# TensorE's order in a tile's second half: where the wide projections stand between new state, attention and the products with the state

### What is the reference?

```python
def _gla_scan(q, k, v, g):                     # per sequence and head
    S0 = jnp.zeros((q.shape[-1], v.shape[-1]), q.dtype)
    def step(S, inp):
        qt, kt, vt, gt = inp
        S = jnp.exp(gt)[:, None] * S + kt[:, None] * vt[None, :]
        return (S, qt @ S)
    return jax.lax.scan(step, S0, (q, k, v, g))[1]

# H = 4 heads, HK = 64, HV = 128
q = (x @ Wq) * HK ** -0.5;  k = x @ Wk;  v = x @ Wv
g = log_sigmoid(x @ gk_w1 @ gk_w2 + gk_b) / 16
o = _gla_scan(q, k, v, g)                      # vmapped
o = o * rsqrt(mean(o * o) + EPS) * rms_w
attn = (o * silu(x @ Wg)) @ Wo
x = _layernorm(x + attn)

h = silu(tlin(x, w1)) * tlin(x, w2)            # hidden size 1024
h = gelu(tlin(h, h1));  h = gelu(tlin(h, h2))
x = _layernorm(x + tlin(h, w3))
```

### What does the change do?

Only the order of TensorE's groups in a tile's second half is changed. Before, in each half of the sequences: new state, attention, a wide projection, products with the state. After: new state, a wide projection, attention, products with the state. In the last tile, which has no next tile to project for, the first half stays as it was, and in the second half the transposes of x1 move ahead of attention.

```diff
                 new_state(t, 0)
+                if not last:
+                    nxt(4)
                 attend_own(t, 0, first)
                 attend_own(t, 1, first)
-                if not last:
-                    nxt(4)
                 attend_state(t, 0)
                 attend_state(t, 1)
                 if not last:
                     nxt(5)
                 new_state(t, 1)
-                attend_own(t, 2, first)
-                attend_own(t, 3, first)
                 if last:
                     pe.wait_ge(st_mid, t * B + B)
                     transpose_x1(lambda b, c: x1[:, b * D + c * P:b * D + (c + 1) * P])
                 else:
                     nxt(6)
+                attend_own(t, 2, first)
+                attend_own(t, 3, first)
                 attend_state(t, 2)
                 attend_state(t, 3)
```

### Where does the old version spend its time?

The page is one execution under the profiler, slowest core; times in us unless marked ns, Lnnn a source line. Parts: engine busy times, 40 slices in busy tenths (PEclk is TensorE's granted clock), DMA queues, the critical chain, the costliest instruction groups (busy, mean ns, idle before and its releaser), DMA issues.

```text
span 1041.4 us, 23618 instructions
## 1 busy us (share of the span) xinstructions
PE 1017.2 (98%) x9464; PEld 845.8 (81%) x9464; DVE 618.7 (59%) x1182; ACT 444.1 (43%) x726; POOL 34.1 (3%) x64
## 2 busy tenths in 40 slices
PE   8899999999999889999999999999999999999997
PEld 5678888787888778888888888888888888888886
DVE  5788888878888875346346346337336436435534
ACT  5566767666576444125116115125214313313411
POOL 2011010110101000000000000000000000000000
PEclk9999999999999999999999999999999999999999
DMA  4322231322213281000000000000000000000000
GB/s 173 106 75 81 76 123 28 124 102 76 93 58 104 94 374 82 1 1 22 0 1 20 0 0 20 0 0 0 20 0 0 20 0 0 20 0 1 21 1 21
DMA packets 17094, 50.45 MB, mean 48 GB/s; under 512 B 1184, under 2 KB 9504, under 8 KB 15648
## 3 DMA queue, kind: packets, MB, share of 16 engines
q1 hardware_dynamic: 17056, 49.90, 13.6%
HBM read 45.70 MB, written 15.73 MB: 59 GB/s over the span
## 4 chain that ended last, share of the span: by engine, by line
PE 91%; issue 3%; DVE 3%; DMA 2%; ACT 0%; SPq 0%; POOL 0%; DVEq 0%; POOLq 0%; ACTq 0%
PE ps L663 56%; PE ps L407 16%; PE ps L741 5%; PE ps L461 4%; PE ps L523 2%; PE ps L558 1%; PE ps L539 1%; DMA w123r<-dw 1%; PE ps L486 1%; PE ps L473 1%; PE ps L503 1%; DMA vg<-in_w_attn 1%; PE ps L567 1%; PE ps L418 1%; DVE x L1106 0%
## 5 line engine op out<-in xcount | busy, mean ns | idle before, releaser
L952 ACT ACTIVATE hf<-ps,cst 128x512 f32<-128x512 f32 x128 | 88.3, 690 | 342.1 <-PE ps L663 342.0
L663 PE MATMUL ps<-ha_hi,wh1r 128*128 128x512 f32 x512 | 200.0, 391 | 0.0
L663 PE MATMUL ps<-ha_lo,wh1r 128*128 128x512 f32 x512 | 199.3, 389 | 0.0
L663 PE MATMUL ps<-hb_lo,wh2r 128*128 128x512 f32 x512 | 199.2, 389 | 0.0
L663 PE MATMUL ps<-hb_hi,wh2r 128*128 128x512 f32 x512 | 199.2, 389 | 0.0
L1308 DVE CAST ha_hi<-hf 128x512 fp32r<-128x512 f32 x64 | 27.3, 427 | 158.3 <-ACT hf L952 158.3
L663 PEld LDWEIGHTS ps<-ha_hi,wh1r 128*128 128x128 f32 x512 | 96.1, 188 | 22.7 <-issue 1.9
L663 PEld LDWEIGHTS ps<-hb_hi,wh2r 128*128 128x128 f32 x512 | 96.1, 188 | 20.0
L663 PEld LDWEIGHTS ps<-hb_lo,wh2r 128*128 128x128 f32 x512 | 96.1, 188 | 19.9
L663 PEld LDWEIGHTS ps<-ha_lo,wh1r 128*128 128x128 f32 x512 | 96.1, 188 | 19.5
L1308 DVE CAST hb_hi<-hf 128x512 fp32r<-128x512 f32 x64 | 31.8, 498 | 126.9 <-ACT hf L952 126.9
(11 more groups left out here) (135 smaller groups left out, 1689.4 us busy)
## 6 DMA issues: line engine op xcount, KB each, us to landing
stage<-in_ffn_w SPq DMA_DIRECT2D x32, 352.0 KB, 3.1
dw<-in_ffn_w SPq DMA_DIRECT2D x8, 1408.0 KB, 7.1
xs<-in_xT SPq DMA_DIRECT2D x8, 512.0 KB, 3.9
xtok<-in_x SPq DMA_DIRECT2D x8, 512.0 KB, 3.8
wh1r<-dw SPq DMA_DIRECT2D x1, 4096.0 KB, 12.3
wh2r<-dw SPq DMA_DIRECT2D x1, 4096.0 KB, 21.6
out<-x SPq DMA_DIRECT2D x7, 512.0 KB, 2.9
w123r<-dw SPq DMA_DIRECT2D x1, 3072.0 KB, 11.7
```

The costliest lines, as they stand in the source:

```text
L663: last = nc.tensor.matmul(dst, as_is(w[:, c, m * P:(m + 1) * P]), as_is(half[:, c, :]), start=c == 0 and half is h_hi, stop=c == n - 1 and ...
L952: nc.scalar.activation(hf[:, m % 2, :], ps[:, m % 4, :], ACT.Gelu, scale=scales[:, layer + 1, m:m + 1]).then_inc(gelu_done, 1)
```

### What were the times without the change?

| | before |
|---|---|
| time, median of 3 runs | 1045.77 us (1044.83 to 1046.98) |
| profiled execution | 1043.34 us, span 1041.4 us |
| TensorE busy (PE) | 1017.2 us, 98% |
| weight loads (PEld) | 845.8 us, 81% |
| VectorE (DVE) | 618.7 us, 59% |
| ScalarE (ACT) | 444.1 us, 43% |
| granted TensorE clock, mean | 0.994 |
| PE in the chain that ended last | 91% |

### Faster or slower?

New time over old: 1.0044, so close to no change.

The kernel became slower: 1050.58 us median of 11 runs (1045.32 to 1053.2) against 1045.0 us (1042.54 to 1048.38) for the kernel before. The ratio is 1.0044, with a 95% interval of 1.0029 to 1.0059, so +4.6 us (+3.0 to +6.2). The profiled execution took 1050.58 us.

A forecast was written before the change was run, and what follows sets the result against it. The prediction took TensorE to set the time in tiles 0 to 6: 0.21 + 2 x 0.31 = 0.83 us a tile, 5.8 us over seven, less 0.7, gives +5.1 us, 1050.9 us, range 1047.3 to 1053.5.

The forecast's parts named there:

- New state and attention no longer overlap: Loop tiles, from new state to attention: losing their overlap costs +0.21 us in the first half, no change in the second.
- The completion wait: Before the products with the state: their wait for attention's last product, hidden by a wide group so far, costs +0.31 us per half.
- What VectorE hides: First half, new state to attention: 0.7 us taken off, half of the seven 0.21, as part may be VectorE's.
- The last tile adds nothing: Last tile: its transposes' estimated 1.5 us wait falls behind the w123r transfer, so it adds nothing to the total.
- The rival, 1043.8 us: Before state products, 0.30 us wait replaces 0.36 us gap; 0.16 us VectorE wait goes: -0.28 us a tile; no separate chance.

The follow-up runs named there:

- both other forms of the first half: First half of the kernel before changed: wide projection ahead of new state, ratio 1.0034; or projection split, four products before attention and two behind, ratio 1.0023.

### Why was the prediction right, and where three of its terms were wrong?

The forecast was +5.1 us (1050.9 us); the ratio gives +4.6 us, with a median of 1050.58 us. The mechanism was the right one: the reordering uncovers a wait of TensorE for its own products. The size came out right in part by luck, because two errors cancelled: TensorE lost more in a tile than was summed (1.20 us against 0.83), and VectorE hid more of it (0.53 us against 0.1). That the medians of before and after lie 5.6 us apart and the ratio says 4.6 shows how far the last tenths can be trusted.

- **Main cause.** The products with the state wait for the completion of attention's last product, and in the new order nothing stands between to hide that. TensorE's gap before them is 0.62 to 0.65 us instead of 0.36 to 0.37, and its waits for its own attention products grew from 0.3 us (once) to 6.2 us (16 times). With two of the projection's six products put back between them in the first half, that gap fell to 0.37 us and the half from 6.17 to 5.87 us, in spite of two more switches between narrow and wide products; the old order takes 5.50. So at least 0.30 of the first half's 0.67 us is the completion. The Trainium skill, page "Perfetto Trace Analysis", section "Tensor Engine Instruction (MATMUL, LD_WEIGHTS)", says that the reported end of a matmul is an estimate, and that write acknowledgement and semaphore come after it; the trace agrees, since the waiting products start 0.30 to 0.43 us after attention's reported end.
- **New state and attention no longer overlap.** The prediction gave 0.21 us for this in the first half and nothing in the second; measured 1.04 - 0.82 = 0.22 and 1.03 - 1.02 = 0.01. Right. The Trainium skill, page "TensorEngine Tiling (Array Packing)", section "Key Properties", says that a change of tiling mode drains TensorE. The trace agrees only for these groups: 0.17 us stand before the wide group behind new state, attention or the products with the state, 0.36 us before attention behind a wide group, and nothing between new state and attention in the first half. Elsewhere the same switch costs less: behind the score levels, 64x64 products too, a wide group follows after 0.04 to 0.05 us, and new state follows the output projection's 256-column products after 0.13. So the switch has no fixed price here, and no run separates what makes it up.
- **The completion wait was sized too small.** It was taken from the last tile, where the two groups were adjacent already: +0.31 us in each half. In loop tiles attention to products took 2.34 and 2.37 us against 1.96 and 1.92: +0.38 and +0.45. The last tile of the new kernel still shows 2.27 us (367.50 to 369.77); why a loop tile takes 0.07 to 0.10 us more is not shown. The products themselves also took 0.08 and 0.07 us more from start to the next group, which the sum had not. TensorE lost 1.20 us a tile, not 0.83.
- **What VectorE hides was sized too small, and sought in the wrong place.** The prediction took off 0.1 us a tile, for a VectorE wait that it suspected beside attention in the first half. In fact VectorE sets the pace from the end of the first half's state products to level 1 of the next tile (the second group of score products), 15.8 us before and after; within it, it waits for TensorE once, for 0.27 us. All of the second half's 0.53 us disappears there, because TensorE had two gaps to give: 0.54 us before the diagonal and 0.68 before level 1, which shrank to 0.35 and 0.36. Changing the first half alone made a tile 45.44 us, the whole loss (45.43); changing the second half alone left it at 44.81, against 44.80. With one VectorE operation of 0.97 us moved from this stretch to an idle slot, the same reordering cost 1.19 us a tile and 7.3 us in all (8.4 at equal granted clock, by an estimate from the runs). So the 4.6 us are mostly the first half's: a tile grew by 0.63 us where it is read here and by 0.68 in the mean of five, which over seven tiles is 4.4 to 4.8 us. Tile 0 is put in here by analogy: its length went with the granted clock from 40 to 66 us, 44.3 to 44.6 us at 0.82 and 41.4 to 41.8 us at 0.95 to 1.00, and the two traces can't be compared there.
- **The last tile adds nothing: wrong, by a stall that the reordering does not explain.** The prediction had the last tile's reordered second half fall behind the transfer of the feed-forward weights (w123r), and it did, its transposes waiting 1.48 us for the middle state as estimated: TensorE's last product with the state ended at 379.2 us and the feed-forward stage started at 381.4. But the last tile took 43.27 us up to there instead of 41.56, and 1.1 us of this is a gap, put down to issue, in the middle of its first level of scores, ahead of the transfer's start, so it counts. Such a stall, of 0.85 to 1.69 us and always before the same instruction, stood in five of the eight traces: the change, the change with VectorE relieved, the second half alone, and both other forms of the first half. It was absent before, before with VectorE relieved, and with the first half alone. So it follows neither half. What it does follow is the DMA queue of the instructions. In each of the eight traces that queue moves a packet of 0.02 MB near the start of the last tile's diagonal, with none in the 9 us ahead of it and the next 4.2 to 6.2 us later. It comes 1.0 to 2.4 us before the diagonal's first load in the three traces without a stall and 0.6 to 1.0 us after it in the five with one, and there the stalled products go on 2.3 to 2.8 us after the packet. So the stall looks like TensorE waiting for its next instructions. That is an agreement in eight single executions, not a test: the packets are not marked with their engine, and what sets their time stays open. Stall and clock together account for the 2.2 us by which changing the second half alone made the kernel slower without lengthening a tile: about 1.0 us in the last tile, and an estimated 1.2 us by the lower granted clock of those runs (0.9918 against 0.9936).
- **The rival, 1043.8 us.** It had the 0.30 us wait take the place of the 0.36 us gap before the state products, and so shorten each half a little. That gap grew from 0.37 to 0.62 us instead, and attention to products by 0.38 us.

### What carries over to other kernels?

When one product waits for another on the same engine, keep independent work of some tenths of a microsecond between them: here two wide products of about 0.23 us each were enough, and all six did no more for that gap. Before adding up an engine's lost time, find the stretches in which another engine sets the pace; a loss of 0.53 us cost nothing in one half of this tile and one of 0.67 us cost nearly all of it in the other, and a busy share of 59% hid that VectorE was the limit for 15.8 of 44.8 us. When a reordering costs nothing, lighten the other engine once and measure again: a hidden cost of 0.5 us a tile showed only then. For differences of 2 us in 1045, look at the granted clock of the runs too: an estimated half of such a difference came here from a mean clock of 0.9918 against 0.9936, and only the tile, read at a clock of 1.00, told the two theories apart.

### What did the runs show of the hardware that was not expected?

- The narrow groups of attention and of the state products have 32 products of the same shape each, but in loop tiles attention's weight loads take 1.72 to 1.79 us and the others' 0.86 to 1.05 us, in every order tried. In attention the two row halves of the array write to the same bank, in new state and the state products to different ones. The Trainium skill, page "TensorEngine Tiling (Array Packing)", section "Gotcha 1: PSUM Pressure", says that row tiles can't use one bank at once. The factor of about two agrees with that, but is no proof: attention also uses only two of the array's four 64x64 quadrants, in turn, and the others all four. No run here changed either alone.
- Moving one operation of 0.97 us on VectorE, of equal work, made the kernel before faster: ratio 0.9968 (0.9954 to 0.9982), 44.21 us a tile instead of 44.80.
- TensorE stood for 0.85 to 1.69 us in the middle of a run of independent small products in five of eight traces (1.11 us before the last three loads of level 0 in the last tile of the changed kernel), with no semaphore to wait for. A packet on the instructions' DMA queue came later in those five than in the other three.
- The time follows the mean granted clock within one kernel: 0.56 to 0.67 us for each 0.001, over 75 and 39 runs. Part of it is tile 0, which took 43.4 to 44.6 us in the five traces where the granted clock from 40 to 66 us was 0.82 to 0.86, and 41.4 to 41.8 us in the three where it was 0.95 to 1.00, whatever the order. In the changed kernel's trace it was 0.50 (the 1.2 GHz level) from 40 to 48 us.
